# Last two heads in query halves, and the four last tails each on a schedule of its own

**Profiler page.** One profiled execution on the slowest core, in us unless ns is written; L12 is line 12 of the kernel. 1 busy time (PEld: TensorE's weight loads), 2 busy tenths in 40 slices (PEclk: granted clock), 3 DMA queues, 4 the chain that ended last, 5 costly groups with the idle time before them and its releaser, 6 DMA issues.

```text
span 1538.3 us, 24135 instructions
## 1 busy us (share of the span) xinstructions
PE 1467.4 (95%) x8576; PEld 1256.5 (82%) x8576; DVE 896.6 (58%) x1825; ACT 1012.9 (66%) x1926; POOL 1018.2 (66%) x964
## 2 busy tenths in 40 slices
PE   6999999999999999999999999999999999999746
PEld 5888888888888888888888888888888888888536
DVE  7555555655565655756555565665556565564256
ACT  5876767776776766767576676766667676676332
POOL 3766666666675757757576675767757576687664
PEclk9999999999999999999999999999999999999869
DMA  4232131313421221322132121222233112221000
GB/s 147 87 87 94 39 101 49 111 50 118 138 84 49 57 69 52 109 62 90 42 99 75 56 90 49 71 82 56 83 110 90 50 43 70 56 63 54 23 1 28
DMA packets 61479, 110.88 MB, mean 72 GB/s; under 512 B 16432, under 2 KB 41776, under 8 KB 61360
## 3 DMA queue, kind: packets, MB, share of 16 engines
q1 hardware_dynamic: 61360, 109.35, 24.0%
HBM read 61.34 MB, written 13.89 MB: 49 GB/s over the span
## 4 chain that ended last, share of the span: by engine, by line
PE 86%; POOL 6%; DVE 4%; ACT 2%; issue 1%; DMA 1%; SPq 0%; ACTq 0%; POOLq 0%; DVEq 0%
PE bank L664 24%; PE bank L637 16%; PE bank L531 11%; PE bank L607 9%; PE bank L592 8%; PE bank L556 6%; PE bank L710 5%; PE bank L722 3%; PE bank L645 2%; PE bank L614 2%; POOL probs_lo L1114 2%; POOL h_lo L1156 1%; POOL heads_T L1120 1%; DVE max_part L965 1%; DVE tanh_h L1022 1%
## 5 line engine op out<-in xcount | busy, mean ns | idle before, releaser
L1114 POOL TENSOR_TENSOR probs_lo<-probs,probs_hi 128x512 fp32r<-128x512 f32 x576 | 743.1, 1296 | 439.9 <-ACT probs_hi L816 439.0
L965 DVE TENSOR_REDUCE max_part<-bank 128x1 f32<-128x512 f32 (+2 forms) x640 | 361.6, 582 | 342.2 <-PE bank L614 217.7
L813 ACT ACTIVATE probs<-bank 128x512 f32<-128x512 f32 x576 | 344.5, 598 | 273.1 <-PE bank L645 188.7
L637 PE MATMUL bank<-Q,K 128*128 128x512 f32 (+3 forms) x1536 | 383.6, 351 | 1.5 <-ACT probs_hi L816 1.5
L816 ACT ACTIVATE probs_hi<-bank 128x512 fp32r<-128x512 f32 x576 | 341.9, 594 | 0.0
L637 PEld LDWEIGHTS bank<-Q,K 128*128 128x128 f32 x1536 | 252.4, 189 | 29.9 <-ACT probs_hi L816 2.4
L664 PE MATMUL bank<-probs_hi,VH 128*128 128x512 f32 (+3 forms) x768 | 255.3, 373 | 0.4 <-POOL probs_lo L1114 0.3
L607 PE MATMUL bank<-K,Q 128*128 128x512 f32 (+3 forms) x768 | 245.7, 361 | 2.6 <-DMA Q<-Q 2.2
L664 PE MATMUL bank<-probs_hi,VL 128*128 128x512 f32 (+3 forms) x768 | 234.6, 346 | 0.0
L664 PE MATMUL bank<-probs_lo,VH 128*128 128x512 f32 (+3 forms) x768 | 234.0, 345 | 0.0
L607 PEld LDWEIGHTS bank<-K,Q 128*128 128x128 f32 x768 | 135.3, 189 | 29.6 <-DVE max_part L965 3.2
(11 more groups left out here) (139 smaller groups left out, 2287.0 us busy)
## 6 DMA issues: line engine op xcount, KB each, us to landing
Q<-Q SPq DMA_DIRECT2D x64, 256.0 KB, 3.6
K<-K SPq DMA_DIRECT2D x64, 256.0 KB, 3.4
recip_bc<-recip_scratch SPq DMA_DIRECT2D x64, 256.0 KB, 3.4
wh<-w_scratch SPq DMA_DIRECT2D x12, 768.0 KB, 4.5
wl<-w_scratch SPq DMA_DIRECT2D x12, 768.0 KB, 6.1
wo_quad<-wo SPq DMA_DIRECT2D x16, 256.0 KB, 3.0
y<-x SPq DMA_DIRECT2D x16, 256.0 KB, 3.8
x_tail<-x SPq DMA_DIRECT2D x13, 256.0 KB, 3.7
```

Of the source, the lines that this page charges most:

```text
L637: last = mm(bk[:, at:at + cols], KX[:, n, P * i:P * i + P], QX[:, n, q0:q0 + cols], start=(KX is K1 and at == 0), stop=(KX is K2 and k not ...
L813: A(pe_[:, g % 2, :], stb[g % 2][:, :], ACT.Exp).then_inc(exp_done, 1)
L965: last = V.reduce_max(mp[:, j, c:c + 1], bk[:, at:at + cols], AX.X)
L1114: G.tensor_tensor(pl[:, g % RING, :], pe_[:, g % 2, :], ph[:, g % RING, :].bitcast(F32), ALU.subtract).then_inc(lo_done, 1)
```

**Old kernel.**

- median of 3 runs: 1543.27 us (1542.69 to 1544.79)
- profiled execution: time, span: 1540.12 us, 1538.3 us
- mean granted TensorE clock: 0.985
- TensorE busy: 1467.4 us (95%)
- VectorE busy: 896.6 us (58%)
- ScalarE busy: 1012.9 us (66%)
- GpSimd busy: 1018.2 us (66%)
- matmuls: 8576

**Computes.**

```python
x = layernorm(x + attn(x)); x = layernorm(x + ffn(x))        # x: (4, 1024, 256), all float32
def attn(x):   # 16 heads of 64, Wq/Wk/Wv (16, 256, 64), Wo (1024, 256)
    scores = where(causal, q @ k.T / 8, -inf)
    y = x + concat_heads(softmax(scores) @ v) @ Wo
    return (y - mean) * rsqrt(var + 1e-3) * gamma + beta
def ffn(x):    # integer weights times 1/127, hidden 768
    return (silu(x @ wg.T) * (x @ wu.T)) @ wd.T
```

**Change tried.**

- The last two heads (HA, HB) are worked in 18 steps of a new order: the first query half of each, then the second. A head has one PSUM bank for both halves instead of a bank per half. Their maxima are computed in steps 5 to 16 of the last quad.
- Their normalisation: for three of the four parts the reciprocal is taken by VectorE directly, 256 columns at a time, on sums that the value product has already spread over 64 rows, and VectorE multiplies. The second half of HA keeps the DMA chain.
- The four last tails (F[0] to F[3]) have step tables. Two are placed around steps 17 to 43 and two around 20 to 51, 36 being the first step with no scores. Within a tail, gamma and beta are applied by VectorE, the down products of the three FFN rounds accumulate in a bank of their own and are added once, and the rounded GLU product is a ScalarE copy of the product rather than a second VectorE multiplication. The tanh waits for the gate product alone.
- The fourth tail of the batch item before (LAST_B) runs at steps 8 to 36 with buffers and banks of its own; one before it (LAST_A) ends a step later.

```diff
+HA, HB = QH - 2, QH - 1
+LAST_STEPS = [
+    [(HA, 0, 0, 512)], [(HA, 1, 128, 384), (HA, 3, 384, 128)],
+    [(HB, 0, 0, 512)], [(HA, 2, 256, 256), (HB, 2, 256, 256)], [(HB, 1, 128, 384), (HB, 3, 384, 128)],
+    [(HA, 0, 512, 512)], [(HA, 1, 512, 512)], [(HA, 3, 512, 512)], [(HA, 2, 512, 512)], [(HA, 4, 512, 512)],
+    [(HA, 5, 640, 384), (HA, 7, 896, 128)],
+    [(HB, 0, 512, 512)], [(HA, 6, 768, 256), (HB, 6, 768, 256)],
+    [(HB, 1, 512, 512)], [(HB, 3, 512, 512)], [(HB, 2, 512, 512)], [(HB, 4, 512, 512)],
+    [(HB, 5, 640, 384), (HB, 7, 896, 128)],
+]
+LAST_DONE = {(HA, 0): (3, 2), (HB, 0): (4, 3), (HA, 1): (12, 6), (HB, 1): (17, 7)}
+EARLY_MAX = {5: [(0, 0)], 6: [(0, 1)], 7: [(0, 2), (0, 3)], 8: [(0, 4)], 9: [(0, 5), (0, 6)], 10: [(0, 7)], 11: [(0, 8), (1, 0)],
+             12: [(1, 1)], 13: [(1, 2), (1, 3)], 14: [(1, 4), (1, 5)], 15: [(1, 6), (1, 7)], 16: [(1, 8)]}
-LAST_A = tail_at(-5, -1, 7, [9, 18, 22], [12, 21, 25], 29)
-LAST_B = tail_at(6, 10, 26, [28, 32, 36], [31, 35, 39], 43)
+LAST_A = dict(tail_at(-5, -1, 7, [9, 18, 22], [12, 21, 25], 30), LN3=27, LN3R=28, OUT=29)
+LAST_B = tail_at(8, 11, 19, [21, 25, 29], [24, 28, 32], 36)
+def final_at(xb, wo, tr, up, down):
+    return dict(XB=xb, WO=wo, YA=wo + 1, C1=wo + 1, R1=wo + 2, A1=wo + 2, R2=wo + 4, N2=wo + 4, TR=tr, X1=tr + 1,
+                UP=up, GLU=[a + 1 for a in up], HL=[a + 1 for a in up], DOWN=down, Y2=down[2] + 1, R3=down[2] + 2, N3=down[2] + 3)
+FINAL = [final_at(17, 28, 33, [36, 38, 40], [38, 40, 42]), final_at(19, 30, 35, [37, 39, 41], [39, 41, 43]),
+         final_at(20, 38, 42, [44, 46, 48], [46, 48, 50]), final_at(21, 39, 43, [45, 47, 49], [47, 49, 51])]
...
+        f_bk = [(misc[0], misc[1], stb[0]), (mxb[0], mxb[1], stb[1]), (pvb[0], pvb[1], stb[0]), (misc[0], misc[1], stb[1])]
...
             for g in range(FIRST, END):      # TensorE; the other engines alike
                 step(g)
-            for g in range(NQ):
-                t_transpose(finals(g), g, final=True)
-            for r in range(3):
-                for g in range(NQ):
-                    t_up(finals(g), r, g)
-                for g in range(NQ):
-                    t_down(finals(g), r, g)
...
+            def f_up(j, r):
+                pe.wait_ge(fdve[j], FDV[f"h{r - 1}" if r else "x1lo"])
...
+            def f_down(j, r):
+                pe.wait_ge(fpool[j], FPL[f"hl{r}"])
+                if r == 0 and j < 2:
+                    pe.wait_ge(hi_done, NG)
+                elif r == 0:
+                    pe.wait_ge(fdve[j - 2], FDV["y2"])
...
+            def f_tanh(j, r):
+                act.wait_ge(fpe[j], FPE[f"g{r}"])
+                if r:
+                    act.wait_ge(fpool[j], FPL[f"hl{r - 1}"])
+                A(F[j].th, two(F[j].gate[:, :]), ACT.Tanh, scale=0.5 * WSCALE).then_inc(fact[j], 1)
+                act.wait_ge(fdve[j], FDV[f"h{r}"])
+                if r:
+                    act.wait_ge(fpe[j], FPE[f"d{r - 1}"])
+                A(F[j].hh, F[j].th, ACT.Copy).then_inc(fact[j], 1)
...
+            def f_glu(j, r):
+                dve.wait_ge(fact[j], FAC[f"tanh{r}"])
+                V.scalar_tensor_tensor(F[j].th, F[j].th, 1.0, two(F[j].gate[:, :]), ALU.add, ALU.mult).then_inc(fdve[j], 1)
+                f_own(j, f"tg{r}")
+                dve.wait_ge(fpe[j], FPE[f"u{r}"])
+                V.tensor_tensor(F[j].th, two(F[j].up[:, :]), F[j].th, ALU.mult).then_inc(fdve[j], 1)
...
+            def last_norm_c0(q):
+                slot, cols = (NH // 2 - 1) % 3, slice(2 * P * q, 2 * P * q + 2 * P)
+                dve.wait_ge(ht_copied, copies_before(NH - 1, 0) + 1)
+                V.reciprocal(rsum[:, cols], rsum[:, cols]).then_inc(last_recip, 1)
+                dve.wait_ge(last_recip, 1 + q)
+                V.tensor_tensor(HT[:, slot, cols], HT[:, slot, cols], rsum[:, cols], ALU.mult).then_inc(last_norm, 1)
+            def last_norm_c1(q):
+                slot = (NH // 2 - 1) % 3
+                here, cols = slice(2 * P * q, 2 * P * q + 2 * P), slice(CH + 2 * P * q, CH + 2 * P * q + 2 * P)
+                if q == 0:
+                    dve.wait_ge(recip_bc, 16 * (NH - 1))
+                    V.tensor_tensor(HT[0:E, slot, CH:S], HT[0:E, slot, CH:S], rsum[0:E, CH:S], ALU.mult)
+                    dve.wait_ge(pv_mm, acc_done(NH - 1, 1) + 1)
+                V.reciprocal(rsum[E:P, cols], pvb[HB - HA][0:E, here]).then_inc(last_recip, 1)
+                dve.wait_ge(last_recip, 3 + q)
+                V.tensor_tensor(HT[E:P, slot, cols], pvb[HB - HA][E:P, here], rsum[E:P, cols], ALU.mult).then_inc(last_norm, 1)
...
+                if g == acc_done(NH - 1, 1) + LAG + 1:      # VectorE's step: first part, GLU between, second part
+                    last_norm_c1(0)
+                for j, r in finals(g, "GLU"):
+                    f_glu(j, r)
+                if g == acc_done(NH - 1, 1) + LAG + 1:
+                    last_norm_c1(1)
```

More of the change, by code:

```diff
@@ L66, with pieces, diagonal, first_step @@
 LAG, RING = 2, 3
+def pieces(g):
+    if g >= LAST_AT:
+        return LAST_STEPS[g - LAST_AT]
+    h, k = divmod(g, NS)
+    return [(h % QH, i, q0, cols) for i, q0, cols in PIECES[k]]
+def diagonal(g):
+    found, at = [], 0
+    for n, i, q0, cols in pieces(g):
+        if q0 == P * i:
+            found.append(at // P)
+        at += cols
+    return tuple(found)
+def first_step(h):
+    return LAST_AT if h == NH - 2 else LAST_AT + 2 if h == NH - 1 else NS * h
+def acc_done(h, c):
+    if h >= NH - 2:
+        return LAST_AT + LAST_DONE[h % QH, c][0]
+    return NS * h + (C1_DONE if c else C0_DONE) - 1
+def copies_before(h, c):
+    return 2 * (NH - 2) + 2 * c + (h - NH + 2) if h >= NH - 2 else 2 * h + c
+EARLY_MAX = {5: [(0, 0)], 6: [(0, 1)], 7: [(0, 2), (0, 3)], 8: [(0, 4)], 9: [(0, 5), (0, 6)], 10: [(0, 7)], 11: [(0, 8), (1, 0)],
+             12: [(1, 1)], 13: [(1, 2), (1, 3)], 14: [(1, 4), (1, 5)], 15: [(1, 6), (1, 7)], 16: [(1, 8)]}
+EARLY_T = [12, 17]
+def max_due(g):
+    h, k = divmod(g + MAX_LEAD, NS)
+    if 0 <= h < NH - 2:
+        return [(h, k)]
+    return [(NH - 2 + a, k) for a, k in EARLY_MAX.get(g - (NG - NST), [])]
+def transpose_due(g):
+    if g - (NG - NST) in EARLY_T:
+        return NH - 2 + EARLY_T.index(g - (NG - NST))
+    h, rest = divmod(g + T_LEAD, NS)
+    return h if rest == 0 and 0 <= h < NH - 2 else None
 def mx_event(h, k):
@@ L200, in build @@
         y_stored, y_inited = [sem(f"y_stored{j}") for j in range(NQ)], [sem(f"y_inited{j}") for j in range(NQ)]
[L201 removed]
+        tail_loaded = [sem(f"tail_loaded{g}") for g in range(2)]
+        f_loaded = [sem(f"final_loaded{j}") for j in range(NQ)]
         out_stored, consts_loaded = sem("out_stored"), sem("consts_loaded")
@@ L490, in _ @@
                 step(g)
-            for g in range(NQ):
-                tail_store(NIT - NQ + g, finals(g), g, final=True)
+            for j in range(NQ):
+                f_store(j)
             sp.wait_ge(out_stored, 16 * NIT)
@@ L657, in pv @@
                 pe.wait_ge(lo_done, g + 1)
-                v0 = E * (n % 2)
                 for t, (VX, px) in enumerate(((VH, ph), (VH, pl), (VL, ph))):
                     at = 0
-                    for i, q0, cols in PIECES[k]:
+                    for n, i, q0, cols in pieces(g):
                         c = q0 // CH
-                        b0 = q0 - CH * c
-                        last = mm(pvb[c][:, b0:b0 + cols], VX[:, i, n // 2, v0:v0 + P], px[:, g % RING, at:at + cols],
-                                  start=(t == 0 and k < 2), stop=(t == 2 and ((k + 1, i) in ((C0_DONE, 2), (C1_DONE, 7)))))
+                        b0, v0 = q0 - CH * c, E * (n % 2)
+                        if g >= LAST_AT:
+                            bk, ends = pvb[n - HA], (g - LAST_AT, i) == LAST_DONE[n, c]
+                        else:
+                            bk, ends = pvb[c], (k + 1, i) in ((C0_DONE, 2), (C1_DONE, 7))
+                        last = mm(bk[:, b0:b0 + cols], VX[:, i, n // 2, v0:v0 + P], px[:, g % RING, at:at + cols],
+                                  start=(t == 0 and i == 0), stop=(t == 2 and ends))
@@ L725, in t_down, with f_transpose @@
                 last.then_inc(tpe[g], 1)
+            def f_transpose(j):
+                pe.wait_ge(fact[j], FAC["n2b"])
+                if j == 0:
+                    pe.wait_ge(y_added, 4 * (NIT - 1) + 2)
+                elif j == 1:
+                    pe.wait_ge(tdve[EXTRA], DV["y22"])
+                elif j == 2:
+                    pe.wait_ge(y_added, 4 * NIT)
+                else:
+                    pe.wait_ge(fdve[0], FDV["h2"])
+                for k in range(KD):
+                    for t in range(2):
+                        last = tr(F[j].up[:, 2 * P * k + P * t:2 * P * k + P * t + P], F[j].rows[:, t, P * k:P * k + P], identf[:, :])
+                last.then_inc(fpe[j], 1)
+            def f_up(j, r):
+                pe.wait_ge(fdve[j], FDV[f"h{r - 1}" if r else "x1lo"])
```

(126 more changed lines are left out.)

343 lines of the change are left out of this document (195 added, 148 removed).

**Forecast.** TensorE starving behind attention was taken as the bound: 1445.5 (attention's end) + 43 (matmuls) + 6 (waits, reciprocals) + 7 (exit) = 1501.5 us against 1538.3, 37 less, rounded to 35; predicted 1508 us, range 1498 to 1521.

**After the run.** New time over old: 0.9828, so faster.

| | before | after |
|---|---|---|
| median | 1542.98 us (4 runs) | 1515.70 us (4 runs, 1515.19 to 1518.31) |
| ratio, 95% interval | | 0.9828 (0.9809 to 0.9848) |
| span of the profiled execution | 1538.3 us | 1513.9 us |
| TensorE busy in it | 1467.4 us | 1466.8 us |
| last value product ends | 1440.3 us | 1455.0 us |

The change makes the kernel 27.3 us faster. TensorE does the same 8576 matmuls in both. The two profiled spans differ by 24.4 us, and 23.8 us of that is TensorE's idle time: 70.9 us in the span before, 47.1 us after. The 7-4-6 at the end of TensorE's row has become 9-7-6.

The account below looks back on a forecast made before the run.

Parts of the forecast that it names:

- Direction and mechanism: Last tails: faster (0.96), as two tails start inside attention, two fill in behind, and gamma and beta move to VectorE.
- the end is TensorE's idle time and not its work: Behind the last value product: TensorE starves, with 7.7, 8.4 and 10.0 us idle in slices from 1440, 1460, 1470 us.
- the FFN rounds of the last tails and half the projections stay behind as a floor: Behind attention: 12 FFN rounds, 37.7 us, half the output projections, about 4, transposes, about 1; summed as 43 us.
- the exit takes 7 us: From last residual addition to the end: 10.8 us for four tails before, about 7 for one.
- about 8 us of matmuls move into attention: Inside attention, TensorE nearly full: grows by 4 us for projections, 1 for transposes, about 3 for FFN rounds.
- 6 us for waits and wide reciprocals: Behind attention: 6 us allowed for waits between tails and wide reciprocals on the path to the last projections.
- attention "ends near 1445.5": End of attention: grows by what moves in, 4, 1 and about 3 us, so it ends near 1445.5.
- holds in in-order queues: Some thirty steps: stalls over a microsecond each give back more than 35 us, near 1550 us; slower: 0.03.

**Why the prediction was right, and which term of it was short.**

The forecast was 1508 us (1498 to 1521) and faster; 1515.7 us was measured, against 1543.0 before. Direction and mechanism held; the gain was 27.3 us where 35 was forecast, mainly because attention grew by more than was allowed for it.

**The main cause of the gain, shown.** Two of the four last tails (each is the output projection, three norms and the FFN of 256 tokens; the first norm is the one with gamma and beta, the second stands ahead of the FFN, the third behind it) do their projections and norms inside attention, so that their FFN matmuls are ready to fill TensorE while the other two are normalised. With the first pair of tails placed behind attention, the second pair moved back with it and everything else of the change kept, the kernel took 1532.7 us: 17.0 of the 27.3 us are lost. With all four in one row behind attention it took 1531.5 us. The 17.0 us are the net of two sides: the early start makes attention end 9.0 us later (1455.0 against 1446.0 us), and what follows is 26.1 us shorter (58.9 against 85.0 us), since the wait of 13.45 us before the transposes, and two more of 2.1 and 3.2 us, are covered. Of the 17.1 us between the two profiled spans 13.9 are idle time of TensorE; in the other 3.2 it is busy for longer with the same 8576 matmuls (1470.0 against 1466.8 us), as more of them run at a lower granted clock (mean 0.987 against 0.991). The order by query halves is what makes the early start possible: the projections of the first two tails need the first half of the last head, and it is accumulated at step 22 of the last 36 instead of step 32.

**The rest of the gain.** Some 8 to 10 us are left when the early start is undone (10.3 by the difference, 8.3 against the kernel before in that run's own session). One part was measured alone: the old kernel with gamma and beta moved from GpSimd to VectorE and nothing else took 1534.8 against 1542.1 us, 7.3 us faster, as TensorE's wait before the transposes fell from 20.0 to 11.8 us. The exit of one tail and not four is 3.8 us shorter by the chains (7.0 against 10.8 us from the last residual addition to the end). These parts were measured in different surroundings and need not add up. The rounded product on ScalarE, the reciprocals by VectorE in place of the DMA path, and what the order by query halves costs by itself were not measured singly; nothing here says what each brings.

**What was right.** That the end is TensorE's idle time and not its work: 1467.4 and 1466.8 us busy in the two traces. That the FFN rounds of the last tails and half the projections stay behind as a floor: 43 us of matmuls were forecast there, and TensorE was busy for 41.7 (the gate and up products of one round, 1.9 us, ran ahead of attention's end). That the exit takes 7 us. That about 8 us of matmuls move into attention: in the run without the second norms of the first two tails and without VectorE's gamma, beta and residual operations for them (described below), TensorE is busy for 7.8 us more up to the last value product than before (1422.4 against 1414.5 us):

```profile
0.00:1440.26 1440.26, 1414.54 (x8232) 1208.54 (x8232) 846.41 (x1700) 988.38 (x1882) 968.54 (x885) 1.00 0.26 76
...
0.00:1449.53 1449.53, 1422.38 (x8281) 1218.42 (x8282) 866.90 (x1750) 992.38 (x1892) 975.71 (x902) 1.00 0.25 75
```

**The term behind attention that was short: 6 us for waits and wide reciprocals.** TensorE stood for 10.2 us there ahead of the exit. With the reciprocals of the last head replaced by copies, and the last row-sum transfers and the multiplication behind them left out, the kernel took 1512.3 us, 3.4 us less. In all, the stretch behind attention was forecast at 56 us (43, 6 and 7) and took 58.9.

**The step that was short: attention "ends near 1445.5".** It was the sum of a starting point, 1437.5 us, and 8 us of matmuls that move in; waits inside attention were put at nothing. The last value product ended at 1455.0 us. The 9.5 us between them have three parts.

- 2.8 us: the starting point was misread. The forecast took 1437.5 us as the end of attention before, from a value product on the chain of waits that starts at 1436.53 us. TensorE's timeline of the kernel before shows one more, ending at 1440.3 us, that the chain did not pass through:

```profile
1439.81 0.45 PE L664 MATMUL bank<-probs_hi,VL 128*128 128x384 f32 x2
```

- 1.3 us: what is left between the 8 us and the 9.3 us by which attention ended later when the holds of the next point were taken away (1449.5 us). Waits that remain, one of 1.65 us among them, and the difference of up to 2 us between executions make it up.
- 5.5 us: holds in in-order queues, where an operation that waits holds up what stands behind it. The forecast named them only as a way to a slower kernel, with more than 35 us lost over some thirty steps; that did not come, but at a few places they cost this much. ScalarE stands up to 4.2 us before the second norm of an early tail, whose factors GpSimd makes only after it has waited for VectorE's statistics of the other early tail; the next exponentials stand behind that norm.

The waits of ScalarE, after (engine, line waited for, total us, times, longest), over 1400 us to the end:

```profile
ACT y L1022 <- POOL shift L1455: 11.2, 4, 4.2
```

No single one of these holds accounts for the 5.5 us. Leaving out VectorE's eight gamma, beta and residual operations of the early tails left the median as it was (1516.1 us). Leaving out the early tails' second norms gave 1513.9 us, with attention's end at 1454.9 us; these 1.8 us are less than the 2.4 us by which the kernel before differs between sessions. There GpSimd stood 3.1 us before the third norm of a tail of the batch item before, whose statistics VectorE took late, and TensorE 3.2 us for the next remainder of the probabilities, behind that norm in GpSimd's queue. Leaving out both brought 6.5 us (1509.2 us) and 1449.5 us. Placing the second norms a step later and reordering GpSimd made it worse, 1523.2 us: the wait moved from ScalarE to GpSimd (5.7 us before one value product), and the second pair's FFN started later. Whether an order exists that keeps all the work and avoids both holds was not tried further.

A hold costs more than the time TensorE stands. Executions differ by up to 2 us before they come to this place, so it is best measured from one value product just ahead of the edited operations to the last one: 24.8 us in the changed kernel, 24.7 and 25.2 with either part left out, 19.4 with both. The lines are the changed kernel and the run with both left out (busy time of TensorE first, granted clock third from the end):

```profile
1430.22:1455.04 24.82, 20.14 (x113) 17.34 (x112) 16.80 (x44) 14.10 (x27) 16.14 (x24) 0.86 0.07 22
...
1430.12:1449.54 19.42, 17.77 (x113) 15.74 (x112) 11.39 (x44) 12.73 (x27) 13.99 (x25) 1.00 0.10 31
```

Of the 5.4 us between them TensorE stands for 3.0, and in the other 2.4 it is busy for longer with the same 113 matmuls, at a granted clock of 0.86 instead of 1.00.

Why the first norm of an early tail is slow on VectorE: its two residual operations, which take 0.48 us each when GpSimd has no wide operation beside them, took 2.26 us together from 1435.58 us in the changed kernel, beside two operations of GpSimd; the two operations of VectorE before them, with an input in PSUM, kept their 0.69 and 0.68 us. The changed kernel's timeline:

```profile
1434.85 1.27 POOL L1401 TENSOR_TENSOR probs_lo<-probs,probs_hi 128x512 fp32r<-128x512 f32 x1 [0.68 <-ACT probs_hi L980]
...
1434.98 0.68 DVE L1231 TENSOR_TENSOR raw<-bank,raw 128x512 f32<-128x512 f32 x1
...
1435.58 2.26 DVE L1275 SCALAR_TENSOR_TENSOR y<-y,rstd,raw 128x256 f32<-128x256 f32 x2
1436.07 1.49 POOL L1443 TENSOR_TENSOR xh<-raw,xh 128x512 fp32r<-128x512 f32 x1
```

The Trainium skill, "SBUF — State Buffer", section "SBUF: two separate sides", states that a VectorE operation with two SBUF inputs and a GpSimd operation that reads SBUF exclude each other for the whole of an instruction, whichever starts first. By that rule VectorE's second operation should have waited for GpSimd's from 1436.07 us and ended just behind it; the trace agrees: GpSimd's ends at 1437.56 and VectorE's pair at 1437.84 us. The first of the pair ended at 1436.40 us, just as far behind GpSimd's at 1436.12. The other early tail's pair took 3.04 us beside two remainders that took 2.69 us together, in the run without second norms.

**What to carry to other kernels.**

When the last stage of a kernel waits on a chain of small operations, starting part of that stage early pays even where it lengthens the stage before: here 9 us were paid and 26 us came back. Price it with a term for every in-order queue that gets new work: ask for each operation placed between two critical ones what it may wait for, because its wait becomes theirs, and add what TensorE loses behind it at the lower clock (here 2.4 us on 3.0 us of standing). When taking away one such hold changes nothing, take away two at once before calling the idea wrong; and read the end of a stage from the engine's timeline, not from the chain of waits, which shows only what it passed through.

**What the runs showed of the hardware.**

- VectorE's reciprocal of 256 columns took 1.75 us, on 64 and on 128 partitions alike, against 0.68 us for adding 512 columns. One of 16 columns takes 0.24 us (median of the kernel before), one of 8 columns 0.18 us.
- VectorE operations whose tensor inputs all lie in SBUF stretched beside GpSimd's 128x512 operations: adding beta took 0.67 us at best and 1.15 to 1.78 us beside them, the operation with gamma 0.47 us at best and 1.47 us at worst.
- A transfer waits for what stands before it in SyncE's queue. In the changed kernel the reciprocals of the last-but-one head were ready at 1447.0 us and their store was issued at 1453.3 us, right behind the store of another tail's output, which waited for that tail's norm:

```profile
1452.87 0.39 SPq L502 DMA_DIRECT2D out<-y_tail  x1
1453.30 0.48 SPq L523 DMA_DIRECT2D recip_scratch<-recip  x1
1455.26 0.45 SPq L527 DMA_DIRECT2D row_sums<-recip_scratch  x1
```

- The granted clock fell to 0.66 in the slice from 1440 us, in which TensorE first stood 3.7 us, and the four transposes behind that wait took 1.11 us, where the same four took 0.60 us in the run without the second norms and VectorE's operations of the early tails, in which TensorE had not stood before them.
- The clock did not fall behind the same wait in every execution. Near 1426 us, where the changed kernel and that run do not yet differ, TensorE stands 1.5 us in both. In the changed kernel the clock of the stretch from 1420 to 1431 us was 0.84, and the down product and the projection behind the wait took 1.90 and 2.85 us; in the other it was 1.00, and they took 1.22 and 1.89 us:

```profile
1425.37 1.90 PE L839 MATMUL bank<-w_down,xh 128*128 128x256 f32 x8 [1.48 <-POOL xh L1443]
1427.07 2.85 PE L716 MATMUL bank<-wo_quad,heads_T 128*128 128x256 f32 x8
...
1426.87 1.22 PE L840 MATMUL bank<-w_down,xh 128*128 128x256 f32 x8 [1.49 <-POOL xh L1463]
1427.93 1.89 PE L717 MATMUL bank<-wo_quad,heads_T 128*128 128x256 f32 x8
```
